# Last attention tile: weighted V ahead of the denominator on VectorE, its transposes inside the first early gate product

## The chip, the cores and the metric

The kernel runs on the 8 cores of one Trainium2 chip, one program on all of them. Each core computes 512 of the 4096 rows of the output (half a sequence). The time is that of the slowest core, in microseconds (us); a lower time is better. Of a measurement of this kernel, a difference of 0.2% (about 0.55 us) is roughly what can be told from no change.

## What is computed

Three residual stages on x of shape 4 x 1024 x 512: a top-2 LoRA feed-forward, an attention-like layer with a gated feed-forward, and the first one again. The change lies in the middle one:

```
qkv = rms(x) @ w_qkv.T
q, k, v = split(qkv);  q = rms(q);  k = rms(k)
w = exp(k)
kv_cum = cumsum(w * v, axis=1);  w_cum = cumsum(w, axis=1)
y = sigmoid(q) * (kv_cum / (w_cum + 1e-06))
u, g = split(y @ w_swiglu.T)
return x + (u * silu(g)) @ w_out.T
```

## The kernel before

A core walks over 8 tiles of 128 tokens (stage 1). Tiles 0 to 3 are the first half of the sequence, of which only the running sums are wanted; tiles 4 to 7 are its own rows. Each of the five engines has one queue, worked strictly in order, and the order is a table of words such as `TE:7` (step TE of tile 7), one table for each engine: `PE_STAGE1`, `DVE_STAGE1`, `ACT_STAGE1`, `POOL_STAGE1`. Before a step an engine waits on semaphores that the other engines raise. Operands of TensorE are split into a high and a low part, and each product is three matmuls (high x high, low x high, high x low).

The steps of the last tiles that matter here (n is the tile):

- `Vhh`, `Vhl`, `Vlh` (TensorE, L476): the product V into the PSUM bank `side_b`. `TE`: four transposes (L462) of exp(-q), which ScalarE wrote to `eq_tok` (a part of `body_tok`), into a half of `bank_pair`. `TWV`: four transposes of w times V (`wv_tok`) into `bank_o`.
- `qsq`, `qexp` (ScalarE, L869, L873): the sum of squares of q, and exp(-q) into `eq_tok`. Between them GpSimd's `qscale` (L1272 `q_ms`, L1274 `q_r`) makes the scale.
- `scanw` (VectorE, L1037 x4 and the small copy L1040): the running sum of w along the tokens, into `cum_w`. `den` (L1111): (exp(-q) + 1) * cum_w into `yf`, which is a part of `body_tok` for even tiles and `w_acc` for odd ones. `wv` (L1098): w times V into `wv_tok`. `scanv` (L1037 x4, L1040): the running sum of w*V, from what `TWV` left.
- `ln`, `rc` (ScalarE, L884, L887): a first guess of 1/den. `nt` (VectorE, L1123, L1126): one Newton step on it. `ymul` (L1131, for the last tile in two halves L1137): y = cum_wv / den. `yhi` (ScalarE, L786) rounds y to its high part, `ylo` (GpSimd L1299 for tiles 4 to 6, VectorE L932 in halves for tile 7) takes the low part. For tile 7 `lna`, `rca`, `nta`, `ymula`, `yhia`, `yloa` are the first half of the features, those with b the second.

Stage 2 is the gated feed-forward: 16 blocks f, each a gate and an up product (L456 to L458, 12 matmuls each) and, later, a down product. For blocks 0 and 1 the columns of tiles 4 and 5 are multiplied ahead of time, within stage 1: `early_gate:0`, `early_up:0`, `early_up:1`, `early_gate:1`, which need `yhi` and `ylo` of tiles 4 and 5 alone. They are the work that lies beside the end of tile 7's chain. Stage 2 itself begins with the columns of tiles 6 and 7, and waits there for `yloa:7`:

```
pe.wait_ge(S["yhi_ready"], TPC - 1)
pe.wait_ge(S["ylo_ready"], TPC - 1)
pe.wait_ge(S["last_ylo"], 1)
```

The first half of a contraction (`range(KT // 2)`) waits for `yloa:7`, the second for `ylob:7`.

Of the kernel before, what the change touches and what calls it, by code (L numbers as in the profile page):

```python
# [27 lines left out]
KT = D // P  # L28
# [56 lines left out]
DVE_STAGE1 = (  # L85
# [7 lines left out]
ACT_STAGE1 = (  # L93
# [7 lines left out]
POOL_STAGE1 = (  # L101
# [43 lines left out]
def build_program(nc, x, resident, stream, bias, gate_bias, consts, out):  # L145
    with ExitStack() as ctx:
# [36 lines left out]
        skip = [skip_all[:, t * D:(t + 1) * D] for t in range(TPC)]  # L183
# [94 lines left out]
        def w_pair(n):  # L278
            return pair[1 if n < PRE and n % 2 else 0]
# [111 lines left out]
        def part_count(f, part):  # L391
            return PARTS * f + part + 1
# [10 lines left out]
        def hidden_banks(f):  # L403

            return (side_a, side_b) if f % 2 else (bank_g, bank_u)
# [143 lines left out]
        def pe_stage1(pe, name, n):  # L549
            m = n - PRE  # L550
            if name == "warm":
                if n == 0:
                    pe.wait_ge(S["const_ready"], 1)
                for _ in range(2):
                    pe.matmul(T2_BANK[:, 0:P], w_acc[:, 0:P], w_acc[:, 0:P], start=True, stop=True)
            elif name == "T1":
                if n == 0:
                    pe.wait_ge(S["ident_ready"], 2)
                pe_transpose_norm(pe, 1, n)
            elif name == "AGh":  # L560
                if n == 0:
                    pe.wait_ge(S["res_hi_ready"], 1)
                    piece_lo_wait(pe, 0)
                pe_lora_a_hi(pe, 1, n)
            elif name == "AGl":
                pe_lora_a_lo(pe, 1, n)
            elif name[0] in "AB" and name[1:] in KIND:
                half, kind = "AB".index(name[0]), name[1:]
                if kind == "hh":
                    pe.wait_ge(S["x1_ready"], n - 1 if n <= PRE else n)  # L570
                    pe.wait_ge(S["xt_hi1"], n + 1)
                elif kind == "lh":
                    pe.wait_ge(S["xt_lo1"], n + 1)
                acc = w_pair(n)[:, 512:512 + W0] if half else w_pair(n)[:, 0:AG + W0]
                final = not half and kind == last_kind("W", n)
                last = pe_product(pe, 1, n, acc, AG + W0 if half else 0, kind, stop=final, step=AGW,
                                  width=W0 if half else AG + W0)
                if final:
                    last.then_inc(S["ag_done1"], 1)
            elif name[0] in "WKVQ" and name[1:3] in KIND:  # L580
                matrix, kind, half = name[0], name[1:3], name[3:]
                kts = {"": range(KT), "a": range(KT // 2), "b": range(KT // 2, KT)}[half]
                if kind == "hh" and half in ("", "a"):
                    pe_bank_free(pe, matrix, n)
                if n == 0 or n == PRE and matrix == "Q":
                    piece = {"W": 1, "K": 4, "V": 6, "Q": 8}[matrix] + (half == "b")
                    if kind == "hh":
                        pe.wait_ge(S["res_hi_ready"], piece + 1)
                    elif kind == "hl":
                        piece_lo_wait(pe, piece)  # L590
                k = 1 if matrix == "W" else 2
                if kind == "hh":
                    pe.wait_ge(S[f"xt_hi{k}"], n + 1)
                elif kind == "lh":
                    pe.wait_ge(S[f"xt_lo{k}"], n + 1)
                o, step = {"W": (AG, AGW), "K": (O_K, D), "V": (O_V, D), "Q": (O_Q, D)}[matrix]
                acc = {"W": w_bank(1, n), "K": K_BANK, "V": V_BANK, "Q": Q_BANK}[matrix]
                final = kind == last_kind(matrix, n) and half in ("", "b") and matrix != "W"
                last = pe_product(pe, k, n, acc[:, :], o, kind, kts, final, step)
                if final:  # L600
                    last.then_inc(S[{"K": "k_done", "V": "v_done", "Q": "q_done"}[matrix]], 1)
            elif name == "TG":
                if n in (2, 3, 4):
                    pe.wait_ge(S["xt_lo1"], PRE)
                elif m == 1:
                    pe.wait_ge(S["x1_ready"], PRE)
                if m > 1:
                    pe.wait_ge(S["cumw_ready"], m - 1)
                pe_lora_t(pe, 1, n)
            elif name == "WBh":  # L610
                if n == 0:
                    pe.wait_ge(S["res_hi_ready"], 4)
                    piece_lo_wait(pe, 3)
                pe_lora_b(pe, 1, n, 0)
            elif name == "WBl":
                pe_lora_b(pe, 1, n, 1)
            elif name == "T2":
                pe_transpose_norm(pe, 2, n)
            elif name == "TPW":
                pe.wait_ge(S["accw"], PRE)  # L620
                pe.wait_ge(S["wv_ready"], PRE)
                pe_transpose4(pe, TPW_BANK, w_acc).then_inc(S["tpw_done"], 1)
            elif name == "TPV":
                pe.wait_ge(S["accv"], PRE)
                pe.wait_ge(S["x1_ready"], PRE)
                pe.wait_ge(S["gt_lo1"], n + 2)
                pe_transpose4(pe, TPV_BANK, wv_acc).then_inc(S["tpv_done"], 1)
            elif name == "TW":
                pe.wait_ge(S["w_ready"], n + 1)
                pe.wait_ge(S["gt_lo1"], min(n + 2, TILES))  # L630
                if m == 0:
                    pe.wait_ge(S["carry_order"], 2)
                pe_transpose4(pe, TW_BANK, w_tok).then_inc(S["tw_done"], 1)
            elif name == "TWV":
                pe.wait_ge(S["wv_ready"], n + 1)
                if m == 0:
                    pe.wait_ge(S["gt_lo1"], n + 1)
                else:
                    pe.wait_ge(S["cumwv_ready"], m)
                pe_transpose4(pe, TWV_BANK, wv_tok).then_inc(S["twv_done"], 1)  # L640
            elif name == "TE":
                pe.wait_ge(S["eq_ready"], m + 1)
                if TE_BANK[n] is side_b:
                    pe.wait_ge(S["wv_ready"], n + 1)
                else:
                    pe.wait_ge(S["x1_ready"], TILES)
                    pe.wait_ge(S["den_ready"], m)
                pe_transpose4(pe, TE_BANK[n], eq_tok).then_inc(S["te_done"], 1)
            elif name == "early_gate":
                p = n  # L650
                pe.wait_ge(S["yhi_ready"], EARLY_TILES[p])
                pe.wait_ge(S["ylo_ready"], EARLY_TILES[p])
                pe.wait_ge(S["rec_lo_ready"], part_count(p, 0))

                pe.wait_ge(*((S["xt_lo2"], TILES), (S["eq_ready"], TPC))[p])
                pe_hidden(pe, hidden_banks(p)[0], p, 0, early_toks(p), range(KT))
            elif name == "early_up":
                p = n
                pe.wait_ge(S["rec_lo_ready"], part_count(p, 1))

                pe.wait_ge(*((S["w_ready"], TILES), (S["wv_ready"], TILES))[p])
                pe_hidden(pe, hidden_banks(p)[1], p, 1, early_toks(p), range(KT))

        def pe_hidden(pe, b, f, part, toks, kts):

            for kt in kts:
                hi, lo = rec(f, part, kt)
                last = mm3(pe, b[:, toks], hi, lo, y_hi[:, kt, toks], y_lo[:, kt, toks], kt == 0, kt == KT - 1)
            return last

        def early_toks(f):
            return slice(0, EARLY_TILES[f] * P)
# [762 lines left out]
```

## Time and profile before

| | |
|---|---|
| median of three runs | 273.25 us (273.18 to 273.27) |
| the profiled execution | 273.16 us |
| its span on core 0, the slowest | 271.3 us (other cores 270.4 to 271.3) |
| TensorE busy | 265.6 us, 98% of the span |
| VectorE, ScalarE, GpSimd busy | 169.1, 110.2, 86.2 us |
| granted clock of TensorE | 0.999 to 1.000 of full speed on every core |

The span runs from the first to the last instruction of a core; the time of the whole execution is 1.86 us longer. All rows below are of core 0, with times from the start of its span.

### The profile page before, as it was taken

The page shows a single profiled execution, that of the slowest core. Times are in us where ns is not written, and L with a number is a line of the kernel's source. Part 1 is how long each engine was busy: PE and PEld are TensorE (multiplying, and loading weights), DVE is VectorE, ACT ScalarE, POOL GpSimd, SP SyncE. Part 2 cuts the span into 40 slices and gives each one's busy share as a digit, 9 for nine tenths or more (in the row PEclk, how much of TensorE's full clock was granted, in tenths as well). Part 3 has the DMA queues.
Part 4 walks back from the last instruction along what each step waited for, and adds up shares of the span by engine and source line. Part 5 has one row for each costly group of instructions (what it writes and reads, how often), then busy time and mean ns, then how long its engine had stood idle before and what let it go on. Part 6 is the DMA issues. An engine that isn't in the chain of part 4 may idle for free.

```text
span 271.3 us, 4131 instructions; the slowest of 8 cores (270.4 to 271.3 us)
## 1 busy us (share of the span) xinstructions
PE 265.6 (98%) x1393; PEld 226.3 (83%) x1393; DVE 169.1 (62%) x404; ACT 110.2 (41%) x207; POOL 86.2 (32%) x161
## 2 busy tenths in 40 slices
PE   7999999999999999989999999999999999999996
PEld 7879898888888988889888888888888888888885
DVE  3588686572878788887733553435544552378973
ACT  3637554452455565466532343332442441112110
POOL 4299789686653664310000000000000000028300
PEclk9999999999999999999999999999999999999999
DMA  6966311006002000203333321333212300000003
GB/s 174 280 209 194 121 37 40 0 0 233 2 2 99 17 2 12 106 2 116 117 116 118 116 57 61 116 116 116 96 47 91 116 2 0 1 0 2 0 39 116
DMA packets 6067, 20.98 MB, mean 77 GB/s; under 512 B 928, under 2 KB 1184, under 8 KB 6048
## 3 DMA queue, kind: packets, MB, share of 16 engines
q1 hardware_dynamic: 6048, 20.73, 23.3%
q8 instruction: 11, 0.18, 0.3%
q14 instruction: 8, 0.07, 0.1%
HBM read 19.68 MB, written 1.05 MB: 76 GB/s over the span
## 4 chain that ended last, share of the span: by engine, by line
PE 94%; DMA 3%; SPq 1%; DVE 1%; issue 0%; ACT 0%; DVEq 0%
PE bank_pair L476 16%; PE bank_u L476 8%; PE side_b L476 8%; PE bank_pair L684 4%; PE bank_pair L687 4%; PE bank_pair L685 4%; DMA raw<-resident 3%; PE bank_pair L458 3%; PE side_b L458 3%; PE bank_pair L456 3%; PE bank_u L458 3%; PE bank_pair L457 3%; PE bank_u L456 3%; PE side_b L456 3%; PE bank_u L457 3%; PE side_b L457 3%
## 5 line engine op out<-in xcount | busy, mean ns | idle before, releaser
L1313 POOL TENSOR_TENSOR skip<-skip,half_bias 128x512 f32<-128x512 f32 x4 | 5.1, 1292 | 124.5 <-DVE body_tok L955 124.5
L476 PE MATMUL bank_pair<-res,xt_hi 128*128 128x512 f32 (+2 forms) x160 | 35.1, 352 | 0.2 <-ACT res L786 0.2
L476 PEld LDWEIGHTS bank_pair<-res,xt_hi 128*128 128x128 f32 x160 | 26.1, 188 | 3.4 <-DVE x L1083 0.5
L932 DVE TENSOR_TENSOR res<-raw,res 128x512 fp32r<-128x512 f32 (+2 forms) x34 | 24.0, 733 | 2.9 <-ACT res L786 2.9
L786 ACT ACTIVATE res<-raw 128x512 fp32r<-128x512 f32 (+2 forms) x36 | 23.4, 681 | 1.1 <-DMA raw<-resident 1.1
L1156 DVE SCALAR_TENSOR_TENSOR hid<-hid,bank_pair 128x512 f32<-128x512 f32 x8 | 5.5, 687 | 22.7 <-ACT hid L910 22.6
L476 PE MATMUL bank_pair<-res,xt_lo 128*128 128x512 f32 (+2 forms) x80 | 18.3, 350 | 0.0
L786 ACT ACTIVATE h_hi<-hid 128x512 fp32r<-128x512 f32 x12 | 7.6, 632 | 24.2 <-DVE hid L1162 24.2
L476 PE MATMUL bank_u<-res,xt_hi 128*128 128x512 f32 x64 | 17.3, 400 | 0.0
L476 PE MATMUL side_b<-res,xt_hi 128*128 128x512 f32 x64 | 17.3, 400 | 0.0
L1156 DVE SCALAR_TENSOR_TENSOR hid<-hid,bank_g 128x512 f32<-128x512 f32 x8 | 5.5, 687 | 18.5 <-ACT hid L910 18.4
L476 PEld LDWEIGHTS bank_pair<-res,xt_lo 128*128 128x128 f32 x80 | 13.5, 188 | 1.6
L910 ACT ACTIVATE hid<-bank_pair 128x512 f32<-128x512 f32 x8 | 4.8, 599 | 24.0 <-PE bank_pair L458 23.7
L820 ACT ACTIVATE norm<-x,mv 128x512 f32<-128x512 f32 x16 | 11.4, 718 | 5.9 <-DVE mv L951 5.6
L932 DVE TENSOR_TENSOR h_lo<-hid,h_hi 128x512 fp32r<-128x512 f32 x12 | 8.3, 692 | 8.4 <-ACT h_hi L786 8.4
L949 DVE BATCH_NORM_STATS2 bn<-x 128x6 f32<-128x512 f32 x16 | 11.1, 692 | 3.7 <-DMA x<-x_rows 2.8
L476 PEld LDWEIGHTS bank_u<-res,xt_hi 128*128 128x128 f32 x64 | 11.4, 188 | 2.0
L476 PEld LDWEIGHTS side_b<-res,xt_hi 128*128 128x128 f32 x64 | 11.2, 188 | 1.9
L910 ACT ACTIVATE hid<-bank_g 128x512 f32<-128x512 f32 x8 | 4.8, 596 | 19.6 <-PE bank_g L458 19.4
L932 DVE TENSOR_TENSOR rec_lo<-raw,rec_hi 128x512 fp32r<-128x512 f32 x18 | 11.8, 683 | 0.0
L932 DVE TENSOR_TENSOR xt_lo<-bank_g,xt_hi 128x512 fp32r<-128x512 f32 x13 | 8.9, 682 | 3.9 <-ACT xt_hi L786 3.8
L786 ACT ACTIVATE xt_hi<-bank_g 128x512 fp32r<-128x512 f32 x13 | 7.7, 595 | 8.0 <-PE bank_g L462 7.9
(330 smaller groups left out, 741.3 us busy)
## 6 DMA issues: line engine op xcount, KB each, us to landing
raw<-stream SPq DMA_DIRECT2D x16, 768.0 KB, 4.7
raw<-resident SPq DMA_DIRECT2D x5, 512.0 KB, 4.8
x<-x_rows SPq DMA_DIRECT2D x8, 256.0 KB, 3.7
skip<-resident SPq DMA_DIRECT2D x2, 512.0 KB, 6.8
out_rows<-skip SPq DMA_DIRECT2D x3, 256.0 KB, 2.1
body_tok<-resident SPq DMA_DIRECT2D x1, 512.0 KB, 4.7
raw<-resident SPq DMA_DIRECT2D x1, 272.0 KB, 6.3
body_tok<-resident SPq DMA_DIRECT2D x1, 256.0 KB, 9.2
```

The source lines that it names most:

```text
L456: pe.matmul(acc, st_hi, mv_hi, start=start, stop=False)
L457: pe.matmul(acc, st_hi, mv_lo, start=False, stop=False)
L458: return pe.matmul(acc, st_lo, mv_hi, start=False, stop=stop)
L476: last = pe.matmul(acc, part[:, kt * P:(kt + 1) * P], res[:, weight, o + kt * step:o + kt * step + width], start=kind == "hh" and kt == 0, ...
L684: pe.matmul(bank_o[t][:, :], hi[:, cols], w_hi, start=f == 0, stop=False)
L685: pe.matmul(bank_o[t][:, :], hi[:, cols], w_lo, start=False, stop=False)
L687: last = pe.matmul(bank_o[t][:, :], lo[:, cols], w_hi, start=False, stop=f == NF - 1)
L786: act.activation(dst, src, ACT.Copy).then_inc(S[ready], 1)
L820: act.activation(norm[k][:, :], rows, ACT.Identity, bias=mv_of[k][n % 2][:, 0:1], scale=-1.0).then_inc(S[f"norm{k}"], 1)
L932: dve.tensor_tensor(lo, src, f32(hi), ALU.subtract).then_inc(S[ready], 1)
L949: o(dve.bn_stats(bn6[:, :], rows))
L1156: dve.scalar_tensor_tensor(out=hid[:, :], in0=hid[:, :], scalar=1.0, in1=gate[:, :], op0=ALU.add, op1=ALU.mult).then_inc(S["gate_used"], 1)
```

## The change

It alters the order of steps at the end of stage 1 on three engines and adds a way to issue the first early gate product in two halves. No instruction is added or removed, and none changes its operands.

```
@@ PE_STAGE1
-    "Vhl:6 Vlh:6 Khh:7 Khl:7 Klh:7 TE:6 TWV:6 Qhh:7 Qhl:7 Qlh:7 TW:7 Vhh:7 Vhl:7 Vlh:7 TE:7 early_gate:0  "
-    "TWV:7 early_up:0 early_up:1 early_gate:1")
+    "Vhl:6 Vlh:6 Khh:7 Khl:7 Klh:7 TE:6 TWV:6 Qhh:7 Qhl:7 Qlh:7 TW:7 Vhh:7 Vhl:7 Vlh:7 TE:7 early_gatea:0  "
+    "TWV:7 early_gateb:0 early_up:0 early_up:1 early_gate:1")
@@ DVE_STAGE1
-    "rlc:1 den:6 scanv:6 nt:6 scanw:7 den:7 ymul:6 wv:7 nta:7 scanv:7 ymula:7 ntb:7 ymulb:7 yloa:7 ylob:7")
+    "rlc:1 den:6 scanv:6 nt:6 ymul:6 scanw:7 wv:7 den:7 scanv:7 nta:7 ymula:7 ntb:7 ymulb:7 yloa:7 ylob:7")
@@ ACT_STAGE1
-    "yhi:5 ln:6 rc:6 kexp:7 qsq:7 qexp:7 lna:7 rca:7 skip:7 yhi:6 lnb:7 rcb:7 yhia:7 yhib:7")
+    "yhi:5 ln:6 rc:6 kexp:7 qsq:7 yhi:6 qexp:7 lna:7 rca:7 skip:7 lnb:7 rcb:7 yhia:7 yhib:7")
@@ pe_stage1
-            elif name == "early_gate":
+            elif name in ("early_gate", "early_gatea", "early_gateb"):
+                kts = {"": range(KT), "a": range(KT // 2), "b": range(KT // 2, KT)}[name[10:]]
                 p = n
...
-                pe_hidden(pe, hidden_banks(p)[0], p, 0, early_toks(p), range(KT))
+                pe_hidden(pe, hidden_banks(p)[0], p, 0, early_toks(p), kts)
```

On TensorE, at the end of stage 1, the four transposes of `wv_tok` stand after six matmuls of the gate product into `bank_g` in place of twelve:

```order
@@ -178,4 +178,5 @@
 L457 MATMUL bank_g<-y_lo,rec_hi 128x256
 L458 MATMUL bank_g<-y_hi,rec_lo 128x256
+L462 MATMUL bank_o<-const,wv_tok 128x128 x4
 L456 MATMUL bank_g<-y_hi,rec_hi 128x256
 L457 MATMUL bank_g<-y_lo,rec_hi 128x256
@@ -184,5 +185,4 @@
 L457 MATMUL bank_g<-y_lo,rec_hi 128x256
 L458 MATMUL bank_g<-y_hi,rec_lo 128x256
-L462 MATMUL bank_o<-const,wv_tok 128x128 x4
 L456 MATMUL bank_u<-y_hi,rec_hi 128x256
 L457 MATMUL bank_u<-y_lo,rec_hi 128x256
```

The rest of TensorE's queue stands as it was; the transposes have moved six matmuls forward.

On VectorE, from the second instruction of `nt:6` to the small copy of `scanv:7`, before the change (L1131 is `ymul:6`, L1111 `den:7`, L1098 `wv:7`, L1123 and L1126 with `w_acc` are `nta:7`):

```order
L1126 SCALAR_TENSOR_TENSOR body_tok<-body_tok,guess 128x512
L1037 SCALAR_TENSOR_TENSOR body_tok<-const,carry_w,bank_pair1 128x128 x4
L1040 COPY carry_w<-body_tok 128x4
L1111 SCALAR_TENSOR_TENSOR w_acc<-bank_pair0,body_tok 128x512
L1131 TENSOR_TENSOR body_tok<-body_tok 128x512
L1098 SCALAR_TENSOR_TENSOR wv_tok<-side_b,scale2_3,w_tok 128x512
L1123 SCALAR_TENSOR_TENSOR w_acc<-w_acc,guess 128x256
L1126 SCALAR_TENSOR_TENSOR w_acc<-w_acc,guess 128x256
L1037 SCALAR_TENSOR_TENSOR body_tok<-const,carry_wv,bank_o0 128x128 x4
L1040 COPY carry_wv<-body_tok 128x4
```

and the same stretch with the change (every line number below the edit in `pe_stage1` is one higher):

```order
L1127 SCALAR_TENSOR_TENSOR body_tok<-body_tok,guess 128x512
L1132 TENSOR_TENSOR body_tok<-body_tok 128x512
L1038 SCALAR_TENSOR_TENSOR body_tok<-const,carry_w,bank_pair1 128x128 x4
L1041 COPY carry_w<-body_tok 128x4
L1099 SCALAR_TENSOR_TENSOR wv_tok<-side_b,scale2_3,w_tok 128x512
L1112 SCALAR_TENSOR_TENSOR w_acc<-bank_pair0,body_tok 128x512
L1038 SCALAR_TENSOR_TENSOR body_tok<-const,carry_wv,bank_o0 128x128 x4
L1041 COPY carry_wv<-body_tok 128x4
L1124 SCALAR_TENSOR_TENSOR w_acc<-w_acc,guess 128x256
L1127 SCALAR_TENSOR_TENSOR w_acc<-w_acc,guess 128x256
```

`ymul:6` has moved ahead of `scanw:7`, `wv:7` ahead of `den:7`, and `nta:7` behind `scanv:7`.

On ScalarE, from `qsq:7` on, before the change (`y_hi<-body_tok` is `yhi:6`):

```order
L869 ACTIVATE body_tok,q_sum<-bank_pair1 128x512
L873 ACTIVATE body_tok<-bank_pair1,q_r 128x512
L884 ACTIVATE guess<-w_acc 128x256
L887 ACTIVATE guess<-guess 128x256
L896 ACTIVATE skip<-x1,skip_ab 128x512
L786 ACTIVATE y_hi<-body_tok 128x4x128
```

and with it:

```order
L870 ACTIVATE body_tok,q_sum<-bank_pair1 128x512
L787 ACTIVATE y_hi<-body_tok 128x4x128
L874 ACTIVATE body_tok<-bank_pair1,q_r 128x512
L885 ACTIVATE guess<-w_acc 128x256
L888 ACTIVATE guess<-guess 128x256
L897 ACTIVATE skip<-x1,skip_ab 128x512
```

`yhi:6` has moved from behind `skip:7` to ahead of `qexp:7`. GpSimd's queue keeps its order, with `qscale:7 ylo:5 skipab:7 ylo:6` at its end.

## Rows read from the trace of the kernel before

**Rows 1.** The first line of the page.

```profile
span 271.3 us, 4131 instructions; the slowest of 8 cores (270.4 to 271.3 us)
```

**Rows 2.** Waits of TensorE over the span: total us, times, longest us.

```profile
PE bank_o L462 <- DVE wv_tok L1098: 0.7, 1, 0.7
```

**Rows 3.** Busy time by stretch: us, then PE, PEld, DVE, ACT, POOL, clock, DMA.

```profile
120.75:247.00 126.25, 126.25 (x577) 103.73 (x576) 64.66 (x103) 43.37 (x76) 3.51 (x7) 1.00 0.22 76
```

**Rows 4.** Timeline of TensorE at stage 1's end: start us, duration us, instruction [idle before].

```profile
112.40 1.08 PE L476 MATMUL side_b<-res,xt_lo 128*128 128x512 f32 x4
113.32 0.60 PE L462 MATMUL bank_pair<-const,body_tok 128*128 128x128 f32 x4
113.68 0.36 PE L456 MATMUL bank_g<-y_hi,rec_hi 128*128 128x256 f32 x1
...
114.44 0.28 PE L456 MATMUL bank_g<-y_hi,rec_hi 128*128 128x256 f32 x1
...
116.02 0.66 PE L462 MATMUL bank_o<-const,wv_tok 128*128 128x128 f32 x4 [0.73 <-DVE wv_tok L1098]
116.43 0.36 PE L456 MATMUL bank_u<-y_hi,rec_hi 128*128 128x256 f32 x1
```

**Rows 5.** Timeline of VectorE, the same stretch.

```profile
110.24 0.69 DVE L1126 SCALAR_TENSOR_TENSOR body_tok<-body_tok,guess 128x512 f32<-128x512 f32 x1
110.85 1.59 DVE L1037 TENSOR_TENSOR_SCAN body_tok<-const,carry_w,bank_pair 128x128 f32<-128x128 f32 x4
112.48 0.90 DVE L1040 COPY carry_w<-body_tok 128x4 f32<-128x4 f32 x1
114.01 0.69 DVE L1111 SCALAR_TENSOR_TENSOR w_acc<-bank_pair,body_tok 128x512 f32<-128x512 f32 x1 [0.64 <-PE bank_pair L462]
114.62 0.68 DVE L1131 TENSOR_TENSOR body_tok<-body_tok 128x512 f32<-128x512 f32 x1
115.22 0.74 DVE L1098 SCALAR_TENSOR_TENSOR wv_tok<-side_b,scale,w_tok 128x512 f32<-128x512 f32 x1
...
116.71 1.60 DVE L1037 TENSOR_TENSOR_SCAN body_tok<-const,carry_wv,bank_o 128x128 f32<-128x128 f32 x4
118.34 0.17 DVE L1040 COPY carry_wv<-body_tok 128x4 f32<-128x4 f32 x1
118.55 0.42 DVE L1137 TENSOR_TENSOR w_acc<-w_acc,body_tok 128x256 f32<-128x256 f32 x1
118.89 0.42 DVE L1123 SCALAR_TENSOR_TENSOR w_acc<-w_acc,guess 128x256 f32<-128x256 f32 x1
...
119.81 0.42 DVE L1137 TENSOR_TENSOR w_acc<-w_acc,body_tok 128x256 f32<-128x256 f32 x1
120.15 0.99 DVE L932 TENSOR_TENSOR y_lo<-w_acc,y_hi 128x256 fp32r<-128x256 f32 x2
```

**Rows 6.** Timeline of TensorE's weight loads at the start of stage 2.

```profile
120.68 0.19 PEld L456 LDWEIGHTS bank_g<-y_hi,rec_hi 128*128 128x128 f32 x1
```

**Rows 7.** Timeline of ScalarE.

```profile
112.12 0.69 ACT L873 ACTIVATE body_tok<-bank_pair,q_r 128x512 f32<-128x512 f32 x1 [1.12 <-POOL q_r L1274]
...
117.17 0.42 ACT L887 ACTIVATE guess<-guess 128x256 f32<-128x256 f32 x1
```

**Rows 8.** Timeline of GpSimd.

```profile
111.19 0.26 POOL L1272 TENSOR_SCALAR q_ms<-q_sum,scale 128x1 f32<-128x1 f32 x1 [2.40 <-ACT body_tok L869]
111.54 0.55 POOL L1274 TENSOR_TENSOR q_r<-q_ms,minus_half 128x1 f32<-128x1 f32 x1
112.05 1.29 POOL L1299 TENSOR_TENSOR y_lo<-w_acc,y_hi 128x512 fp32r<-128x512 f32 x1
...
113.49 0.26 POOL L1263 TENSOR_SCALAR skip_ab<-mv,rs 128x1 f32<-128x1 f32 x1
```

**Rows 9.** Timelines of GpSimd and of VectorE at 34 us.

```profile
34.05 1.33 POOL L1272 TENSOR_SCALAR k_ms<-k_sum,scale 128x1 f32<-128x1 f32 x1 [0.60 <-ACT w_tok L860]
...
34.04 1.21 DVE L932 TENSOR_TENSOR res<-body_tok,res 128x1024 fp32r<-128x1024 f32 x1
```

## The prediction

> **What bounds the kernel now.** I read the waits of TensorE first. Its queue is full almost everywhere: of the stretch from the start of stage 2 to the tail, 126.25 us long, it is busy for all 126.25 us [rows 3]. So what TensorE gains ahead of 120.75 us comes off the end undiminished, and a gain on another engine counts only as far as it brings TensorE forward. Between 98 us and that stretch it has one wait: 0.7 us for `wv_tok`, ahead of the transposes `TWV:7` [rows 2].
>
> Then the timelines around that wait. TensorE reaches `TWV:7` after the twelve matmuls of the early gate product, stands for 0.73 us and starts at 116.02; the up product follows at 116.43 [rows 4]. VectorE shows why: behind `scanw:7` it waits 0.64 us for `TE:7`, runs `den:7` from 114.01 and `ymul:6` from 114.62, and only then `wv:7`, 115.22 to 115.96 [rows 5]. V itself was finished at 112.40 + 1.08 = 113.48 [rows 4]. That is the wait the change goes for.
>
> The reader should see a second bound close behind the first. Stage 2 starts with `yloa:7`. VectorE starts it at 120.15, it takes about 0.42, and the first weight load that depends on it starts at 120.68, just behind [rows 5, 6]. From 114.01 to 120.15 VectorE's rows follow each other without a gap. So TensorE arriving 0.8 us earlier wins nothing by itself: `yloa:7` must move too, and **the gain is what the chain of tile 7 on VectorE gains.**
>
> **The change part by part.** No instruction is added or removed, and no DMA is moved, so all terms are shifts of start times. I follow the new order.
>
> *`ymul:6` ahead of `scanw:7`.* It needs the result of the instruction before it, `nt:6`, 110.24 + 0.69, and a dependent start follows some 0.04 later (118.34 + 0.17 to 118.55 is 0.04): 110.97, ending at 111.65 with its 0.68 [rows 5]. The next instruction starts 0.60 behind it (114.62 to 115.22), so `scanw:7` starts at 111.57 and not at 110.85. Its small copy asks to start 1.63 later (110.85 to 112.48), at 113.20 [rows 5]. The cover for these 0.72 us is the 0.64 us of waiting ahead of `den:7` and the copy's long 0.90.
>
> *What the copy waits for.* The copy of 4 columns took 0.90 us at 112.48, and 0.17 at 118.34 [rows 5]. It ended at 113.38, 0.04 after GpSimd's `ylo:5` (112.05 + 1.29 = 113.34) [rows 8]. The two engines do not run these two at once: the copy stood until `ylo:5` was through. It also happens the other way round. GpSimd's `k_ms` on one column took 1.33 us at 34.05, where VectorE ran a subtraction of two SBUF operands from 34.04 to 35.25; `q_ms`, the same operation, took 0.26 at 111.19 [rows 8, 9]. The Trainium skill ("SBUF — State Buffer", section "Who interferes with whom") has this as a lock: a VectorE instruction with two SBUF inputs contends with a GpSimd instruction that reads SBUF, and whichever issues first holds the port pair to its end; by that rule, which both rows bear out, the moved `ymul:6` costs a step on GpSimd.
>
> *That cost.* `ymul:6` multiplies two SBUF operands and would now run from 110.97 to 111.65. GpSimd wants `q_ms` at 111.19, in the middle of it; before, VectorE ran a scan there, one input of which is in PSUM, and `q_ms` passed in 0.26. Held to 111.65, it ends about 0.13 later (35.25 to 35.38), at 111.78 in place of 111.45 [rows 8, 9]. So `q_r`, `qexp:7` and `ylo:5` all move by about 0.33: `qexp:7` from 112.12 to 112.45, ending 113.14 [rows 7], and `ylo:5` ends at about 113.65. Bounds of this delay: 0, if `q_ms` passes beside `ymul:6`, and about 0.5, if GpSimd takes longer to get going. I take 0.3, nearest to the 34 us row.
>
> *`yhi:6` ahead of `qexp:7`.* It waits for `ymul:6`, starts at about 111.69 and occupies ScalarE for some 0.6, to about 112.3. `qexp:7` cannot start before 112.12 in any case and, with the delayed scale, not before 112.4. So the rounding costs nothing while that cover is there, and about 0.15 without it. Gone from its old place it frees ScalarE later, where nothing waits: the guess of the second half, done at 117.17 + 0.42, is used at 118.89 [rows 5, 7].
>
> *`TE:7` on TensorE.* Its matmuls started at 113.32, when `qexp:7` had been done since 112.81 [rows 4, 7]. With `qexp:7` ending at 113.1 it starts on time or up to 0.1 late. The first early gate half also needs `ylo:5`; 113.65 is just where it starts now, 113.68. Again 0 to 0.1.
>
> *`wv:7` ahead of `den:7`.* It needs V (113.48) and the copy ahead of it, which now ends with `ylo:5`: 113.64 + 0.04, and `wv:7` starts at about 113.72, 1.50 earlier than before. `TWV:7` starts 0.80 behind it (115.22 to 116.02): 114.52. On TensorE the slot behind six gate matmuls is 114.44, or up to 0.1 later [rows 4]. The two meet; the 0.73 us wait is gone. `den:7` follows `wv:7` at 114.38, 0.37 later than before, which delays only the guesses.
>
> *The rest of the chain.* `scanv:7` started 0.69 behind `TWV:7` (116.02 to 116.71) [rows 4, 5]; now 114.52 + 0.69 = 115.21, by then `den:7` is through. To `ymula:7` it took 1.84 (116.71 to 118.55), and from there to `yloa:7` 1.60 (to 120.15). But `nta:7` has moved behind the scan and comes on top: 0.92, as `ntb:7` takes to its product (118.89 to 119.81) [rows 5]. So `yloa:7` starts at 115.21 + 1.84 + 0.92 + 1.60 = 119.57. **Gain 120.15 - 119.57 = 0.58 us.** What was won at `TWV:7` is 1.50; 0.92 goes back, because `nta:7` used to fill the time before the transposes were ready.
>
> TensorE reaches stage 2 about 0.8 earlier (0.73 of waiting and a few hundredths for the restart [rows 2, 4]) and then waits some 0.2 us for `yloa:7`. This new wait is a part of the 0.58, not a cost beside it. `ylo:6` on GpSimd, now started at about 114.1, is long done. ScalarE's and VectorE's work for block 0 shifts with `yhib:7` and `ylob:7`, by the same 0.58.
>
> **The sum.** The profiled execution took 273.16 us, its span is 271.3 [rows 1]: 273.16 - 0.58 = 272.58. The runs' median lies 0.09 above the profiled execution, so 272.67 on their scale. I say **272.65 us**, 0.22% under the median.
>
> **The rivals.**
>
> *The lock does not bite `q_ms`, and more is gained.* If GpSimd gets its port between `nt:6` and `ymul:6`, or ahead of it, then `ylo:5` ends at 113.34, the copy at 113.38 and `wv:7` starts at V's end plus 0.09 (`TE:7` ended at 113.92, `den:7` started at 114.01 [rows 4, 5]), 113.57. `TWV:7` is then set by TensorE's slot, 114.44, and `yloa:7` starts at 119.49: a gain of 0.66, up to the 0.8 of TensorE's own bound if the dependent steps run closer. 272.45 to 272.6. Against it stands the 34 us row. Chance 0.18.
>
> *GpSimd's delay lands on TensorE and most of the gain is lost.* Four things now hang on `ymul:6` within 0.1 us of each other: `q_ms`, `qexp:7`, `TE:7`, and `ylo:5` ahead of the gate product. If the delay is 0.6 rather than 0.3, `TE:7`, `wv:7` and `TWV:7` each come 0.3 later and the gain is about 0.28: 272.95. Chance 0.27 for a gain between 0.2 and 0.5.
>
> *Slower: the copy of `scanw:7` misses GpSimd's gap.* With `yhi:6` early, `ylo:6` no longer waits until 116.92 but starts behind the two small `skip_ab` operations, that is 0.4 us after `ylo:5`, at about 114.1, and runs 1.29 (113.49 + 0.26 - 113.34 = 0.41 [rows 8]). If the copy gets no turn in that gap it ends at 115.4, `wv:7` starts at 115.4, `TWV:7` at 116.2, `scanv:7` at 116.9, and `yloa:7` at 116.9 + 4.36 = 121.26: a loss of 1.1, 274.35. It decides at a copy that asks later than about 114.05; I put it at 113.20. And in the trace of before the copy got its turn at once, with `skip_ab` queued behind `ylo:5` as well. Chance 0.04; another 0.03 for no gain or a small loss from anything else.
>
> **How the numbers follow.** The forecast, a gain of 0.5 to 0.65, has 0.48, the first rival 0.18, the second 0.27, the rest 0.07. The bound of 0.2%, which is about what a measurement can tell from no change, lies at a gain of 0.55, inside the forecast's own range: two thirds of it and the first rival lie beyond. Faster 0.52, same 0.43, slower 0.05. The range reaches from the first rival's far side to the middle of the second: 272.42 to 272.95.
>
> **What the next profile would show.** TensorE: no wait at `TWV:7` above 0.1, and a new one of about 0.2 at the first weight load of stage 2, for `y_lo` of VectorE. `q_ms` of tile 7 takes about 0.6 and not 0.26. `wv:7` starts near 113.7, `scanv:7` near 115.2, `yloa:7` near 119.6. The `carry_w` copy takes about 0.5. It would be wrong if `TE:7` starts later than 113.5, if that copy ends after 114, or if stage 2 starts with no wait (then TensorE, not tile 7's chain, was the bound).

## The result, and the profile after the change

The changed kernel takes 272.71 us (median of 15 runs, 272.45 to 272.96), the kernel before, on the same chips, 273.25 us (15 runs, 273.13 to 273.69). The ratio is 0.9979, with a 95% interval of 0.9972 to 0.9985: 0.54 us faster. That is clear of zero. Against the line of 0.2% that the prediction drew for what counts as a change it cannot be placed: the ratio is 0.21% below 1, the two medians are 0.20% apart, and the interval reaches from 0.15 to 0.28%. Of the experiments below, a few executions ran on cores with a lower granted clock and took over 20 us longer; the ratios leave them out.

Two things to know before the timelines are laid side by side. The profiled core reached the end of stage 1 0.36 us later in this execution than in the one before: `TW:7`, the transposes of w for tile 7, which the change does not touch, started at 110.11 before and at 110.47 now. The cores of one execution differ there by more, 109.25 to 110.11 us before. So from here on I count from the start of `TW:7`. And "stage 2" stands for its first weight load, the one that waits for `yloa:7`.

The timeline of TensorE, changed kernel, core 0 (start us, duration us, instruction, idle before it and what ended it), which answers to [rows 4]:

```profile
110.47 0.60 PE L462 MATMUL bank_pair<-const,w_tok 128*128 128x128 f32 x4
...
112.76 1.08 PE L476 MATMUL side_b<-res,xt_lo 128*128 128x512 f32 x4
113.69 0.60 PE L462 MATMUL bank_pair<-const,body_tok 128*128 128x128 f32 x4
114.15 0.36 PE L456 MATMUL bank_g<-y_hi,rec_hi 128*128 128x256 f32 x1
...
114.92 0.66 PE L462 MATMUL bank_o<-const,wv_tok 128*128 128x128 f32 x4
115.33 0.36 PE L456 MATMUL bank_g<-y_hi,rec_hi 128*128 128x256 f32 x1
```

The idle time ahead of the transposes of `wv_tok` is gone, and they stand at 114.92 - 110.47 = 4.45 in place of 5.91. `TE:7` is on time (3.22 behind `TW:7`, 3.21 before), the gate product 0.11 late (3.68 in place of 3.57).

The timeline of VectorE, same stretch, to set beside [rows 5]:

```profile
110.61 0.69 DVE L1127 SCALAR_TENSOR_TENSOR body_tok<-body_tok,guess 128x512 f32<-128x512 f32 x1
111.33 0.69 DVE L1132 TENSOR_TENSOR body_tok<-body_tok 128x512 f32<-128x512 f32 x1
111.94 1.58 DVE L1038 TENSOR_TENSOR_SCAN body_tok<-const,carry_w,bank_pair 128x128 f32<-128x128 f32 x4
113.56 0.52 DVE L1041 COPY carry_w<-body_tok 128x4 f32<-128x4 f32 x1
114.11 0.75 DVE L1099 SCALAR_TENSOR_TENSOR wv_tok<-side_b,scale,w_tok 128x512 f32<-128x512 f32 x1
114.78 0.68 DVE L1112 SCALAR_TENSOR_TENSOR w_acc<-bank_pair,body_tok 128x512 f32<-128x512 f32 x1
115.61 1.60 DVE L1038 TENSOR_TENSOR_SCAN body_tok<-const,carry_wv,bank_o 128x128 f32<-128x128 f32 x4 [0.15 <-PE bank_o L462]
...
119.97 0.42 DVE L933 TENSOR_TENSOR y_lo<-w_acc,y_hi 128x256 fp32r<-128x256 f32 x1
```

`wv:7` starts 1.47 us earlier against `TW:7` (3.64 in place of 5.11), `scanv:7` 1.46 (5.14 in place of 6.60). From `scanv:7` to `yloa:7` it is now 4.36 us, and was 3.44: the 0.92 of `nta:7`. What is left is 0.54.

GpSimd and ScalarE, the same core, beside [rows 7, 8]:

```profile
111.55 0.60 POOL L1273 TENSOR_SCALAR q_ms<-q_sum,scale 128x1 f32<-128x1 f32 x1 [2.39 <-ACT body_tok L870]
112.24 0.55 POOL L1275 TENSOR_TENSOR q_r<-q_ms,minus_half 128x1 f32<-128x1 f32 x1
112.76 1.30 POOL L1300 TENSOR_TENSOR y_lo<-w_acc,y_hi 128x512 fp32r<-128x512 f32 x1
...
114.41 1.29 POOL L1300 TENSOR_TENSOR y_lo<-body_tok,y_hi 128x512 fp32r<-128x512 f32 x1
...
112.06 0.63 ACT L787 ACTIVATE y_hi<-body_tok 128x512 fp32r<-128x512 f32 x1 [0.70 <-DVE body_tok L1132]
112.82 0.69 ACT L874 ACTIVATE body_tok<-bank_pair,q_r 128x512 f32<-128x512 f32 x1
```

`q_ms` of tile 7 takes 0.60 us where it took 0.26. It ends at 112.15, 0.13 behind `ymul:6` (111.33 + 0.69 = 112.02).

And the weight loads of TensorE where stage 2 begins, beside [rows 6]:

```profile
120.13 0.19 PEld L458 LDWEIGHTS bank_pair<-y_hi,rec_lo 128*128 128x128 f32 x1
120.50 0.19 PEld L456 LDWEIGHTS bank_g<-y_hi,rec_hi 128*128 128x128 f32 x1 [0.18 <-issue]
120.61 0.19 PEld L457 LDWEIGHTS bank_g<-y_lo,rec_hi 128*128 128x128 f32 x1
```

Loads follow each other every 0.12 us; this one comes 0.37 behind the last, so TensorE stands 0.25 us at the door of stage 2, that is, ahead of its first weight load. The profile labels it "issue" and not "VectorE": the row alone does not name what ended it, but it starts 0.53 behind `yloa:7`, as it did before (120.15 to 120.68). From there TensorE is full again:

```profile
120.50:247.00 126.50, 126.49 (x578) 104.02 (x578) 64.91 (x104) 43.48 (x76) 3.55 (x8) 1.00 0.23 75
```

### The profile page after: what moved, and what is told of

Its sections match the earlier page's. It is cut to its first block, busy times and chain, and to the rows that moved or that the text cites. A ratio compares the mean times of both kernels' runs of the same rounds, so it can differ in the third digit from the quotient of the medians.

```text
span 271.1 us, 4134 instructions; the slowest of 8 cores (270.0 to 271.1 us)
## 1 busy us (share of the span) xinstructions
PE 266.9 (98%) x1393; PEld 227.5 (84%) x1393; DVE 169.0 (62%) x404; ACT 110.4 (41%) x207; POOL 86.7 (32%) x161
## 4 chain that ended last, share of the span: by engine, by line
PE 98%; issue 0%; ACT 0%; POOL 0%; DVE 0%; POOLq 0%
PE bank_pair L476 16%; PE side_b L476 8%; PE bank_u L476 8%; PE bank_pair L685 4%; PE bank_pair L688 4%; PE bank_pair L686 4%; PE bank_g L456 3%; PE bank_pair L456 3%; PE bank_u L456 3%; PE bank_pair L458 3%; PE side_b L458 3%; PE side_b L456 3%; PE bank_u L458 3%; PE bank_g L458 3%; PE bank_pair L457 3%; PE bank_u L457 3%
```

## The experiments

Eight kernels, each one or two edits away from the changed kernel or from the one before. The times of one kernel spread over 0.4 to 1.1 us between executions, as much as the effects sought or more. So each kernel is read twice: by its time against the kernel before, timed together with it on the same chip, and by its profile, as the mean over the 8 cores of the distance from the start of `TW:7`. The cores agree within 0.05 us on the distances up to stage 2. All in us, to the start of each step; the last column is what is left of the span from the start of stage 2 on.

| kernel | wv:7 | TWV:7 | yloa:7 | stage 2 | rest |
|---|---|---|---|---|---|
| before | 5.11 | 5.91 | 10.04 | 10.57 | 150.60 |
| changed | 3.64 | 4.45 | 9.49 | 10.03 | 150.54 |
| 1 unsplit | 3.64 | 5.15 | 10.13 | 10.67 | 150.63 |
| 2 yhi:6 late | 3.64 | 4.46 | 10.47 | 11.00 | 150.61 |
| 3 no copies | 3.48 | 4.46 | 9.24 | 9.78 | 150.57 |
| 4 ymul:6 from PSUM | 3.48 | 4.34 | 9.33 | 9.86 | 150.64 |
| 5 TensorE's part alone | 5.12 | 5.91 | 10.04 | 11.24 | 150.65 |
| 6 before, no copies | 5.11 | 5.91 | 9.94 | 10.54 | 150.66 |
| 7 ymul:6 late | 3.48 | 4.34 | 10.21 | 10.74 | 150.64 |
| 8 edits 3 and 4 | 3.48 | 4.34 | 9.12 | 9.66 | 150.63 |

The last column hardly moves, 150.54 to 150.66, while the start of stage 2 moves from 9.66 to 11.24. That is the prediction's first step measured: whatever is won or lost ahead of stage 2 arrives at the end whole, to within the 0.12 us by which these means differ.

**1. The product unsplit.** The transposes stand behind all twelve matmuls again, so this is the kernel before with VectorE's and ScalarE's part of the change alone:

```
-TE:7 early_gatea:0 TWV:7 early_gateb:0 early_up:0
+TE:7 early_gate:0 TWV:7 early_up:0
```

> The changed kernel, but the transposes TWV:7 stand behind all twelve matmuls of the early gate product again. Times count from the start of TW:7 (the transposes of w for tile 7), since the time up to there differs between executions: in the changed kernel TWV:7 stands at 4.45, yloa:7 at 9.50 us, in the one before at 5.91 and 10.04. Theory (the chain of tile 7 to yloa:7 decides): TWV:7 has six slots more ahead of it, 5.12, everything behind it moves by 0.67, yloa:7 at 10.17; no wait at TWV:7, a wait of about 0.9 at stage 2. Time 273.3, no different from before or 0.1 over. Rival (the gain is the removed 0.73 us wait of TensorE at TWV:7, which is gone here too): 272.7.

Ratio to before 1.001 (0.9998 to 1.0021). `TWV:7` at 5.15, `yloa:7` at 10.13, stage 2 at 10.67, within 0.04 of what the chain theory had. There is no wait at `TWV:7` in this kernel either, and nothing is gained: the wait has moved to the door of stage 2, where the first weight load comes 1.08 us behind the last early one. In this kernel the profile's waits of TensorE name it, with a part of its length:

```profile
PE bank_g L456 <- DVE y_lo L933: 0.7, 1, 0.7
```

The rival, that the 0.73 us wait at the transposes was the cost and its removal the gain, falls.

**2. yhi:6 at its old place.**

```
-qsq:7 yhi:6 qexp:7 lna:7 rca:7 skip:7 lnb:7
+qsq:7 qexp:7 lna:7 rca:7 skip:7 yhi:6 lnb:7
```

> The changed kernel, but yhi:6 on ScalarE stands behind skip:7 again, so ylo:6 on GpSimd starts about 3 us later, beside nta:7 and ymula:7 of VectorE, which read two SBUF operands each. Theory (GpSimd and such instructions of VectorE do not run at once): either ylo:6 runs first and VectorE's chain stands for about 1.2 us, or VectorE goes first and ylo:6 ends behind it; stage 2 starts 1.0 to 1.6 us later than in the changed kernel, 273.7 to 274.3. Rival (they run side by side, and yhi:6 was moved only to fill ScalarE's wait): yloa:7 stays at 9.50 us behind TW:7, ylo:6 ends ahead of it, 272.7.

Ratio 1.002 (1.0009 to 1.0031), stage 2 at 11.00, 0.97 later than in the changed kernel: the size was a little under the range of 1.0 to 1.6, the mechanism the one expected. VectorE and GpSimd on the slowest core of this kernel:

```profile
117.23 0.42 DVE L1124 SCALAR_TENSOR_TENSOR w_acc<-w_acc,guess 128x256 f32<-128x256 f32 x1
117.69 1.40 DVE L1127 SCALAR_TENSOR_TENSOR w_acc<-w_acc,guess 128x256 f32<-128x256 f32 x1
119.12 0.43 DVE L1138 TENSOR_TENSOR w_acc<-w_acc,body_tok 128x256 f32<-128x256 f32 x1
...
117.46 1.35 POOL L1300 TENSOR_TENSOR y_lo<-body_tok,y_hi 128x512 fp32r<-128x512 f32 x1 [3.22 <-ACT y_hi L787]
```

`ylo:6` asks while the first instruction of `nta:7` is under way, gets in behind it, and the second instruction, both of whose tensors lie in SBUF, takes 1.40 us in place of 0.43. So the early rounding on ScalarE is not there to fill ScalarE: it keeps GpSimd's `ylo:6` out of the way of `nta:7`, and without it the rest of the change is slower than no change. In the kernel before, `ylo:6` ran as late without harm, because `nta:7` was through by 116.76 and VectorE ran `scanv:7` beside it, 1.60 us as ever:

```profile
116.92 1.29 POOL L1299 TENSOR_TENSOR y_lo<-body_tok,y_hi 128x512 fp32r<-128x512 f32 x1 [3.17 <-ACT y_hi L786]
```

It is the move of `nta:7` behind `scanv:7` that makes the early `yhi:6` necessary.

**3. Without the two small copies** of tile 7, and the wait behind each.

```
             dve.wait_ge(S[ready], m + 1)
+            if m == TPC - 1:
+                return
             dve.tensor_copy(carry[:, :].unsqueeze(2), by_kt(cum)[:, :, P - 1:P])...
```

> The changed kernel without the two small copies of the running sums behind scanw:7 and scanv:7, which carry to a next tile that does not exist (the output is the same). Theory: wv:7 no longer stands behind a copy that waits for GpSimd's ylo:5 and starts 0.2 us earlier, but TWV:7 stays at 4.45 behind TW:7, since its slot on TensorE is set by the gate product, which waits for ylo:5 itself; the copy of scanv:7 frees 0.2 us on the chain, yloa:7 at 9.30, 272.5. Rival (TensorE's own work is the bound by now): yloa:7 earlier, but the start of stage 2 and the time as they are, 272.7.

Ratio 0.9972 (0.9961 to 0.9982). `wv:7` 0.16 earlier, `TWV:7` where it was, `yloa:7` 0.25 earlier, stage 2 at 9.78. It is 0.25 and not 0.2 because the transposes' weights no longer come last. With `wv_tok` ready ahead of the slot, the four of them take 0.60 us and not 0.66 (so too in run 1, where the copies stand and the slot is later), and `scanv:7` comes 0.05 earlier; the other 0.20 is the copy of `scanv:7`:

```profile
114.58 0.60 PE L462 MATMUL bank_o<-const,wv_tok 128*128 128x128 f32 x4
```

**4. ymul:6 with one operand in PSUM.** `nt:6` writes into the bank that `TWV:7` fills later, and `TWV:7` waits for `ymul:6` to be through with it, which it has been for 2.8 us by then:

```
+if n == TILES - 1:
+    pe.wait_ge(S["yf_ready"], m)
...
+final = TWV_BANK if n == TILES - 2 else rows
...
-dve.scalar_tensor_tensor(out=rows, in0=rows, scalar=2.0, in1=near, ...)
+dve.scalar_tensor_tensor(out=final, in0=rows, scalar=2.0, in1=near, ...)
...
-dve.tensor_tensor(yf[m % 2], yf[m % 2], cum_wv, ALU.mult)...
+dve.tensor_tensor(yf[m % 2], TWV_BANK if n == TILES - 2 else yf[m % 2], cum_wv, ALU.mult)...
```

> The changed kernel, but nt:6 writes its result into a PSUM bank and ymul:6 reads it there (the bank of TWV:7, free at that time), so ymul:6 has one SBUF input. Same output. Theory (two SBUF inputs hold GpSimd off): q_ms of tile 7 takes 0.26 us in place of 0.60, q_r starts 0.33 earlier, ylo:5 ends 0.3 earlier, the copy of scanw:7 takes about 0.2 in place of 0.52, the gate product starts 0.1 earlier, and with it TWV:7 (4.35) and yloa:7 (9.40): 272.6. exp(-q) of tile 7 then waits for yhi:6 and comes only 0.1 earlier. Rival (q_ms is long for another reason, such as the moved order as such): q_ms stays at 0.60 and nothing moves, 272.7, or later by ymul:6's slower PSUM read (some 0.07).

Ratio 0.9975 (0.9965 to 0.9985); the time alone does not tell it from the changed kernel, the profile does. The rows that answer the question, slowest core:

```profile
110.91 0.69 DVE L1135 TENSOR_TENSOR body_tok<-bank_o,body_tok 128x512 f32<-128x512 f32 x1
111.52 1.58 DVE L1040 TENSOR_TENSOR_SCAN body_tok<-const,carry_w,bank_pair 128x128 f32<-128x128 f32 x4
113.14 0.18 DVE L1043 COPY carry_w<-body_tok 128x4 f32<-128x4 f32 x1
...
111.13 0.27 POOL L1276 TENSOR_SCALAR q_ms<-q_sum,scale 128x1 f32<-128x1 f32 x1 [2.40 <-ACT body_tok L872]
```

The same multiplication in the same place, 0.69 us as before, now with `q_ms` running in the middle of it in 0.27. Of `ymul:6`, only the memory of one operand is different. So the 0.60 in the changed kernel is the second SBUF operand, and not the order of the steps. The copy is down to 0.18, `TWV:7` 0.11 earlier, stage 2 0.17 earlier (I had said 0.1: here, too, the transposes found their weights ready). The exp(-q) of tile 7 came 0.23 earlier and not 0.1.

**5. TensorE's part alone.** The kernel before with the product split and the transposes in the middle.

```
-TE:7 early_gate:0 TWV:7 early_up:0
+TE:7 early_gatea:0 TWV:7 early_gateb:0 early_up:0
```

> The kernel before with TensorE's part of the change alone: TWV:7 behind six matmuls of the early gate product, the other three tables as they were. Times count from the start of TW:7. Theory (wv:7 decides when TWV:7 runs, and TensorE stands until then): TWV:7 stays at 5.91, TensorE waits about 1.4 us there in place of 0.73, has six matmuls (0.69) more to do behind it and reaches stage 2 at 11.26 in place of 10.57, while yloa:7 stays at 10.04. Time 0.69 more than before, 273.95. Rival (transposes earlier in the queue help by themselves): 273.2 or less.

Ratio 1.0023 (1.0012 to 1.0033). `TWV:7` does not move, TensorE waits there 1.4 us in place of 0.73, and stage 2 starts 0.67 later though `yloa:7` is where it was:

```profile
PE bank_o L462 <- DVE wv_tok L1099: 1.4, 1, 1.4
```

**6. The kernel before without the copies.** The edit of the third run.

> The kernel before without the two small copies behind scanw:7 and scanv:7 (the same edit as in the third run, on the kernel before; same output). Theory (in the kernel before, TensorE's own queue and the chain of tile 7 reach stage 2 within 0.05 us of each other): yloa:7 comes 0.2 earlier, 9.84 behind TW:7, but stage 2 only 0.04 earlier (10.53), 273.2, no difference. Rival (tile 7's chain alone was the bound before the change): stage 2 0.2 earlier, 273.05.

Ratio 1.0002 (0.9993 to 1.0012), stage 2 0.03 earlier. `yloa:7` gains 0.10 and not 0.2:

```profile
116.88 1.59 DVE L1037 TENSOR_TENSOR_SCAN body_tok<-const,carry_wv,bank_o 128x128 f32<-128x128 f32 x4
118.61 0.42 DVE L1139 TENSOR_TENSOR w_acc<-w_acc,body_tok 128x256 f32<-128x256 f32 x1
```

`ymula:7` starts 0.14 behind the scan's end, where the instruction behind the scan of run 3 (`nta:7`, which does not need the scan's result) starts within 0.05; why it does is open. Stage 2 gains less still, as TensorE comes to its door only now: its loads follow each other every 0.12 us there without a break. The same edit is worth 0.25 in the changed kernel.

**7. ymul:6 behind den:7.** No hold on `q_ms`, at the price of a later `yhi:6` and `ylo:6`.

```
-nt:6 ymul:6 scanw:7 wv:7 den:7 scanv:7
+nt:6 scanw:7 wv:7 den:7 ymul:6 scanv:7
...
-qsq:7 yhi:6 qexp:7 lna:7 rca:7 skip:7
+qsq:7 qexp:7 lna:7 rca:7 yhi:6 skip:7
```

> The changed kernel, but ymul:6 stands behind den:7 (nt:6 scanw:7 wv:7 den:7 ymul:6 scanv:7), and yhi:6 behind rca:7, since it needs ymul:6. So q_ms is not held off, but ylo:6 falls beside nta:7. Theory: q_ms 0.26 us, the copy of scanw:7 ends 0.3 earlier, wv:7 at 3.48 and TWV:7 at 4.35 behind TW:7; scanv:7 starts 0.2 later than in the changed kernel, behind ymul:6, and its small copy or nta:7 stands behind ylo:6 for 0.5 us or more: yloa:7 at 10.1 to 10.5, stage 2 at 10.6 to 11.0, 273.3 to 273.7. Rival (no such holding off at nta:7): yloa:7 at 9.75, 272.95.

Ratio 1.0014 (1.0005 to 1.0024). `q_ms` is back at 0.27 us with both operands of `ymul:6` in SBUF, now that `ymul:6` runs elsewhere. `wv:7` and `TWV:7` come as early as with the PSUM operand, but `scanv:7` starts 0.39 later than in the changed kernel, behind `ymul:6` (I had said 0.2), and its copy then stands behind `ylo:6`:

```profile
117.35 0.51 DVE L1041 COPY carry_wv<-body_tok 128x4 f32<-128x4 f32 x1
...
116.53 1.30 POOL L1300 TENSOR_TENSOR y_lo<-body_tok,y_hi 128x512 fp32r<-128x512 f32 x1 [2.69 <-ACT y_hi L787]
```

Stage 2 is at 10.74, 0.17 behind the kernel before. The early `ymul:6` costs 0.33 us on GpSimd and is still the better place.

**8. Edits 3 and 4 together.**

> The changed kernel with both edits of the third and the fourth run: no copies behind scanw:7 and scanv:7, and ymul:6 reading nt:6's result from PSUM. Same output. Theory: yloa:7 at 9.12 behind TW:7, which no longer decides; TensorE's own queue does, full from TW:7 on, and the first weight load of stage 2 comes at 9.67 (in the changed kernel alone it would be free at 9.78, and the gate product starts 0.1 earlier here). That is 0.9 less than before, 272.35. Rival (something else holds TensorE, such as the last transposes or the second half's wait for ylob:7): stage 2 at 9.78 or later, 272.5.

272.35 us (5 runs, 272.19 to 272.58) against 273.21 for the kernel before, timed with it: ratio 0.9965 (0.9951 to 0.9978). Stage 2 at 9.66, 0.91 earlier than before and 0.37 earlier than with the change alone. The weight loads at its door on the slowest core:

```profile
119.76 0.19 PEld L458 LDWEIGHTS bank_pair<-y_hi,rec_lo 128*128 128x128 f32 x1
119.92 0.19 PEld L456 LDWEIGHTS bank_g<-y_hi,rec_hi 128*128 128x128 f32 x1
```

0.16 us apart, the same as in the kernel before (120.52 and 120.68), against 0.37 in the changed one. So TensorE's queue and the chain of tile 7 are level again, 0.9 us further forward. Stage 2 came within 0.01 of the 9.67 I had said, but I had said that TensorE's queue alone would decide. With loads every 0.12 us, the 0.16 still hold some 0.04 us of waiting for `yloa:7`, while the queue, with its shorter transposes, is through about 0.05 sooner than I had it. By the times this version is faster than the kernel before; it was not timed together with the changed kernel and the two intervals overlap, so between those two only the profiles speak.

## Why the prediction was right, and where it was off

*TensorE is full behind 120.75 us, so a gain arrives whole.* Right: the mean rest of the span is the same within 0.12 us in ten profiles.

*The chain of tile 7 to `yloa:7` decides, not the wait at the transposes.* Right for this change, and shown from both sides. Run 1 has no wait at the transposes and no gain; run 5 has the transposes in the middle and loses 0.67, since an earlier place in an in-order queue is worth nothing ahead of the operand. But the chain decides only because TensorE's own part came forward with it. In the kernel before the two bounds lie 0.04 us apart, and run 6, which brings the chain forward by 0.10 and TensorE not at all, gains 0.03. Each part of the change alone starts stage 2 later (by 0.10 in run 1, by 0.67 in run 5); together they gain 0.54.

*The size, 0.58 us at `yloa:7`.* Measured 0.55, and 0.54 at stage 2. The terms, against `TW:7` of before at 110.11: `scanw:7` predicted at 111.57, measured 111.94 - 0.36 = 111.58. `q_ms` late by 0.33, measured 0.34. `wv:7` 113.72, measured 113.75. `TWV:7` 114.52, measured 114.56. `scanv:7` 115.21, measured 115.25. `yloa:7` 119.57, measured 119.61. The 0.03 or 0.04 that were off were lost by `wv:7` already: the sum worked out a delay of 0.33 and then took 0.3 for `ylo:5`, which ended 0.36 later, and the copy ended behind it.

*`TE:7` and the gate product on time or up to 0.1 late.* `TE:7` on time, the gate product 0.11 late, behind `ylo:5`. That is a limit of its own: with the copies gone (run 3) `TWV:7` stayed at 4.46, and with `ylo:5` early (run 4) it came to 4.34. In the changed kernel both limits, VectorE's and TensorE's, lie within a few hundredths of each other, as the sum had them.

*The lock on `q_ms`, taken from one row at 34 us.* Right, and run 4 separates it from the order of the steps. The Trainium skill ("SBUF — State Buffer", section "Who interferes with whom") says that a VectorE instruction with two SBUF inputs contends with a GpSimd instruction that reads SBUF, that the lock on the shared ports is exclusive, and that issue order decides which of the two blocks. The runs agree in both directions: GpSimd's 0.26 became 0.60 behind VectorE, VectorE's 0.43 became 1.40 behind GpSimd. The long copy, which the prediction set beside the 34 us row, is no case of two inputs: it reads one SBUF tensor and was held all the same, so what holds it is shown by its own rows (0.90, 0.52, 0.51 us) and not by that rule.

*TensorE about 0.8 earlier at stage 2, with a new wait of about 0.2.* Its last early load comes 0.75 earlier (120.13 - 110.47 = 9.66 against 120.52 - 110.11 = 10.41), and the wait is 0.25.

*The rival that the lock would not bite (0.66 gained)* did not happen; run 4 shows what it would have been worth, 0.71 at stage 2. *The rival in which GpSimd's delay lands on TensorE* is present at 0.11 us of the gate product and no more. *The slower rival* did not happen: the copy asked 0.85 us ahead of `ylo:6` (113.56 against 114.41) and had its turn between GpSimd's instructions. But the place of `yhi:6` matters more than the prediction said. A later `yhi:6` (run 2) lets `ylo:6` collide with `nta:7` and the change turns into a loss of 0.43. What I had put down as free ("the rounding costs nothing while that cover is there") is in fact a condition of the gain, and the prediction gave no price for its absence on that side. It spoke of 0.15 on ScalarE and of `ylo:6` as long done, and run 2 shows 0.97 through GpSimd once `ylo:6` is late. That the change had `yhi:6` in the right place kept this out of the sum; the prediction did not see it.

*The chances.* The measured change lies on the line of 0.2%, and which side of it a measurement falls on is luck at this size; the forecast gave 0.52 to the far side and 0.43 to the near one. Its own parts (two thirds of 0.48, and 0.18) make 0.50.

## What to carry to other kernels

Ahead of a dense stretch of the bounding engine, look for the last event it needs there, and not for its largest wait on the way: here a wait of 0.73 us could go without any gain (run 1), and 0.54 came when a chain on another engine came forward too. When an instruction of VectorE with two SBUF operands is moved, look at what GpSimd does at the new time; a one-column operation held for 0.33 us moved steps on TensorE, VectorE, ScalarE and GpSimd, by 0.1 to 0.35 us (run 4 against the changed kernel), and putting one operand in PSUM set it free. A short filler taken out of a gap (`nta:7`) comes back at its full length when it lands on the chain.

## What the runs showed of the hardware

A copy of 4 columns that takes 0.17 us alone took 0.90, 0.52, 0.51 and 0.18 us when GpSimd's subtraction had 0.86, 0.50, 0.48 and 0.15 us left to run. `scalar_tensor_tensor` on two SBUF tensors was held behind such a subtraction: 1.40 in place of 0.43 us. A scan with ones in SBUF and its data in PSUM was not (1.58 to 1.60 us with and without GpSimd beside it), nor were `wv:7` and `den:7`, each with one input in PSUM: 0.75 and 0.68 us beside `ylo:6` in the changed kernel, 0.74 and 0.69 without it before. The multiplication with one operand in PSUM took the same 0.69 us as with both in SBUF. GpSimd got in between two dependent instructions of VectorE, 0.04 us apart, in run 2. And four transposes whose weights come at the last moment took 0.66 us and not 0.60, which moved what waits for them by 0.05.
